# Expert gates spread by transfers, constant matmuls placed in TensorE's waits, the input in pieces and the output by halves

## What was changed

- The expansion matmuls `E1.c` of layer 1's feed-forward go. The 16 rows of gates are turned once, in fp32, copied out, stored to DRAM by SyncE and read back to five buffers of 128 rows, two experts each. The accumulation runs six steps behind instead of four, with eight hidden buffers instead of six.
- `keep_busy` issues matmuls of constants (bfloat16, 512 columns) whose result nobody reads, ahead of column turns (`FILL`), at the end of the three attentions, and at the head of layer 3's feed-forward.
- The input is loaded in four pieces, with a semaphore for each half; all loads but `ctxT` are issued by SyncE, and the large ones (`ctxV`, the 4 MB of layer 0's weights and what follows) only after the input and the small tables are there.
- Bias and eviction of `k1a` and `k1b` are ScalarE's, ahead of the first columns; their rotation goes from VectorE to GpSimd, behind layer 0's attention keys. The copy of layer 0's values goes from VectorE to ScalarE.
- In attention 1 the second half's queries and values are placed later, in attention 3 the queries too; the splits of layer 2's first weights are placed later on ScalarE and GpSimd.
- The last accumulation, the last additions and the store of the output go by halves.

```diff
-L1_LAG = 4
+L1_LAG = 6
+GATES_TURNED = 3
 TIE = 1e-37
+FILL = {(3, 0): 7, (4, 0): 16, (5, 0): 12, (6, 1): 13, (7, 0): 24}
...
-            if t == (i == 1) and i:
-                queries(i, 1)
+            if i == 1 and t == 1:
+                columns(2, 1)
             if i == 1 and t == 2:
+                job("q1a.1", 1, 1)
+                job("q1b.1", 1, 1)
+            if i == 1 and t == 5:
                 job("v1.1", 2, 4)
+            if i == 3 and t == 0:
+                queries(3, 1)
...
-        if c == L1_LAG - 1:
-            job("gt1", 1, 1)
-        if L1_LAG <= c < 8 + L1_LAG:
-            job(f"E1.{c - L1_LAG}", 2, 1)
+        if c == GATES_TURNED:
...
+        HID1 = HID + [PB[:, 0, :], PB[:, 1, :], gate_ring[:, 0, :], gate_ring[:, 1, :]]
+        GT1 = PB[0:16, 2, :]
+        flat_v1 = VX[1][:, :, :, :, :].rearrange("p b h j d -> p (b h j d)")
+        SPREAD1 = [flat_v1[:, 0:TOK], flat_v1[:, TOK:2 * TOK], OC[:, :], ON[:, :, :].rearrange("p t n -> p (t n)"),
+                   XT[0][:, :]]
...
+            for p in range(2):
+                for bb in range(2):
+                    at = 8 * bb + 4 * p
+                    sp.dma_start(X[64 * bb:64 * bb + 64, 4 * p:4 * p + 4, :],
+                                 io["x"][at:at + 4].rearrange("t s d -> s t d")).then_inc(ld_x[p], 16)
...
+            for p in range(2):
+                sp.wait_ge(ld_x[p], 32)
+            sp.wait_ge(ld_small, 48)
+            sp.dma_start(ctxV, io["ctxV"]).then_inc(ld_ctxV, 16)
+            sp.dma_start(stage[:, 0:L0W], io["w_l0"]).then_inc(ld_l0, 16)
+            sp.dma_start(rows[:, :], io["rows"].partition_broadcast(P)).then_inc(ld_rows, 16)
             sp.dma_start(wb[:, :], io["wb"]).then_inc(ld_wb, 16)
...
+            for bb in range(2):
+                sp.dma_start(maskI[64 * bb:64 * bb + 64, :, :],
+                             io["mask"][8 * bb:8 * bb + 8].rearrange("t q k -> q t k")).then_inc(ld_mask, 16)
+            for bb in range(2):
+                sp.dma_start(ctxR[64 * bb:64 * bb + 64, :, :],
+                             io["ctx"][8 * bb:8 * bb + 8].rearrange("t s d -> s t d")).then_inc(ld_ctxR, 16)
...
+            wait_read(sp, "gt1", 2)
+            sp.dma_start(kept_gates1[:, :], GT1).then_inc(l1_kept, 16)
+            sp.wait_ge(l1_kept, 16)
+            for c in range(8):
+                i = c % len(SPREAD1)
+                if c >= len(SPREAD1):
+                    sp.wait_ge(l1_gated, c - len(SPREAD1) + 1)
+                for j in range(2):
+                    sp.dma_start(SPREAD1[i][64 * j:64 * j + 64, :],
+                                 kept_gates1[2 * c + j, :].partition_broadcast(64)).then_inc(ld_spread1[i], 16)
...
-            sp.wait_ge(x_final, 1)
-            for bb in range(2):
-                sp.dma_start(io["y"][8 * bb:8 * bb + 8].rearrange("t s d -> s t d"), X[64 * bb:64 * bb + 64, :, :])\
-                    .then_inc(stored, 16)
-            sp.wait_ge(stored, 32)
+            for p in range(2):
+                sp.wait_ge(x_final, p + 1)
+                for bb in range(2):
+                    at = 8 * bb + 4 * p
+                    sp.dma_start(io["y"][at:at + 4].rearrange("t s d -> s t d"),
+                                 X[64 * bb:64 * bb + 64, 4 * p:4 * p + 4, :]).then_inc(stored, 16)
...
-            rsqrt(0)
             pool.wait_ge(ld_small, 48)
             settle(pool.tensor_tensor(headcol[:, :], const("headof")[:, 0:HP], const("headof")[:, HP:H], ALU.add))
             pool.wait_ge(ld_ctxT, 16)
             keys(0, 0)
+            rsqrt(0)
+            pool.wait_ge(xn_ready[1], 1)
             keys(0, 1)
             attention_keys(0)
+            by_key = lambda x: x.rearrange("p (b k) -> p b k", k=S)
+            wait_read(pool, "k1a", 2)
+            settle(pool.tensor_tensor(by_key(KT[:, :]), by_key(KT[:, :]), over(const("cos1"), 16), ALU.mult))
+            wait_read(pool, "k1b", 2)
+            settle(pool.tensor_tensor(by_key(KT2), by_key(KT2), over(const("sin1"), 16), ALU.mult))
...
+            wait_read(pool, "s2")
             split_qkv(0)
-            split_qkv(1)
             rsqrt(6)
...
+            split_qkv(1)
             def next_pair(hp):
...
-            act.dma_start(ctxV, io["ctxV"]).then_inc(ld_ctxV, 16)
-            act.dma_start(rows[:, :], io["rows"].partition_broadcast(P)).then_inc(ld_rows, 16)
-            for bb in range(2):
-                act.dma_start(maskI[64 * bb:64 * bb + 64, :, :],
-                              io["mask"][8 * bb:8 * bb + 8].rearrange("t q k -> q t k")).then_inc(ld_mask, 16)
-            act.dma_start(stage[:, 0:L0W], io["w_l0"]).then_inc(ld_l0, 16)
-            for bb in range(2):
-                act.dma_start(ctxR[64 * bb:64 * bb + 64, :, :],
-                              io["ctx"][8 * bb:8 * bb + 8].rearrange("t s d -> s t d")).then_inc(ld_ctxR, 16)
...
+            def second_keys(name, out, bias):
+
+                for p in range(2):
+                    wait_full(act, name, p + 1)
+                    act.activation(half(out, p), half(slot(name), p), ACT.Identity, bias=bias).then_inc(read(name), 1)
+
+            def first_values():
+
+                act.wait_ge(ld_ctxV, 16)
+                act.wait_ge(cleared, 8)
+                for j in range(2):
+                    r = slice(64 * j, 64 * j + 64)
+                    ins = act.activation(VX[0][r, :, :, j, 0:8], ctxV[r], ACT.Copy)
+                ins.then_inc(vx_ready, 1)
+
+            second_keys("k1a", KT, col("bk1"))
+            second_keys("k1b", KT2, col("bk1p"))
             columns(0)
...
-                if c == L1_LAG - 1:
-                    gate_columns("gt1", GT[:, :])
+                if c == GATES_TURNED:
+                    for p in range(2):
+                        wait_full(act, "gt1", p + 1)
+                        act.activation(half(GT1, p), half(slot("gt1"), p)[0:16], ACT.Copy).then_inc(read("gt1"), 1)
 
             load_table(ACT.Exp)
             wait_full(act, "U.8")
+            act.wait_ge(l1_gated, 4)
...
-            dve.wait_ge(ld_x, 32)
-            norm(0, X)
-            dve.wait_ge(ld_small, 48)
             for p in range(2):
-                rope1_cos("k1a", col("bk1"), KT, p)
+                dve.wait_ge(ld_x[p], 32)
+                stats_of(0, X, p)
             for p in range(2):
-                wait_read(dve, "k1a", p + 1)
-                rope1_sin("k1b", col("bk1p"), KT, big[:, 2, :], p, k_ready)
-            dve.wait_ge(ld_ctxV, 16)
-            dve.wait_ge(cleared, 8)
-            for j in range(2):
-                r = slice(64 * j, 64 * j + 64)
-                ins = dve.tensor_copy(VX[0][r, :, :, j, 0:8], ctxV[r])
-            ins.then_inc(vx_ready, 1)
+                scale(0, X, p)
...
-                if c >= 6:
-                    dve.wait_ge(acc_full, ACC_COUNT["l1"] + c - 5)
-                dve.tensor_tensor(HID1[c % 6], SG[c % 2], slot(f"U.{c}"), ALU.mult).then_inc(read(f"U.{c}"), 1)
+                if c >= 8:
+                    dve.wait_ge(acc_full, ACC_COUNT["l1"] + c - 7)
...
+                i = c % len(SPREAD1)
+                dve.wait_ge(ld_spread1[i], 32 * (c // len(SPREAD1) + 1))
                 wait_read(dve, f"U.{c}")
-                dve.tensor_tensor(HID1[c % 6], HID1[c % 6], slot(f"E1.{c}"), ALU.mult)\
-                    .then_inc(read(f"E1.{c}"), 1)
+                dve.tensor_tensor(HID1[c % 8], HID1[c % 8], SPREAD1[i], ALU.mult).then_inc(l1_gated, 1)
...
-            settle(dve.tensor_tensor(gates, gates, over(wsum, 16, 2), ALU.mult))
-            three_parts(gates, lambda i: G3[:, :, 16 * i:16 * i + 16], 16, rest)
+            dve.tensor_tensor(gates, gates, over(wsum, 16, 2), ALU.mult).then_inc(gates_ready, 1)
...
-                dve.tensor_tensor(A3[e % 2], A2[e % 6], SPREAD[i], ALU.mult).then_inc(l3_gated, 1)
+                if e < 15:
+                    dve.tensor_tensor(A3[e % 2], A2[e % 6], SPREAD[i], ALU.mult).then_inc(l3_gated, 1)
+                else:
+                    for p in range(2):
+                        dve.tensor_tensor(half(A3[e % 2], p), half(A2[e % 6], p), half(SPREAD[i], p), ALU.mult)\
...
+            def keep_busy(name, n):
+
+                s = take(pe, name)
+                for _ in range(n):
+                    pe.matmul(s[:, 0:512], sel[:, 0, :], sel[:, 0:4, :].rearrange("p k n -> p (k n)"), start=True, stop=True,
+                              skip_group_check=True)
...
+                keep_busy(name, FILL.get((n, p), 0))
...
+                    if t == T + 2:
+                        keep_busy({0: "x.1.0", 1: "ot1.1", 3: "ot3.1"}[i], 8)
...
-                        if u == 0:
-                            v[1]()
+                        if u in v[1]:
+                            v[1][u]()
...
+                      {1: lambda: rows_to_columns(2, 1), 2: second_half_queries,
+                       5: lambda: project_values(1, weight("wv1"), [1])})
...
```

(75 more changed lines are left out.)

31 lines of the change are left out of this document (13 added, 18 removed).

## The computation

```python
x = x + _L0_xattn_ref(_layernorm(x), ctx, ctx)             # causal, blocks of 64 tokens
x = x + _L0_ffn_ref(_layernorm(x), ...)                    # 8 experts over fixed slices of the tokens, gelu
x = x + _L1_xattn_ref(_layernorm(x), ctx, ctx, ...)        # rotary keys and queries
x = x + _L1_ffn_ref(_layernorm(x), ...)                    # 16 experts, the best 4 of them by gate, and 2 shared
x = x + _L2_xattn_ref(_layernorm(x), ctx, ctx)
x = x + _L2_ffn_ref(_layernorm(x), ...)                    # a gated attention over 8 experts per head, then an MLP
x = x + _L3_xattn_ref(ctx, _layernorm(x), mask, ...)       # masked
x = x + _L3_ffn_ref(_layernorm(x), ...)                    # each of 16 experts takes its best 32 tokens

def _L1_ffn_ref(...):
    scores = sigmoid(x @ w_gate.T)                         # ... top 4 of 16, normalized: combine[t, e]
    g = silu(einsum('th,efh->tef', x, w1_e)); u = einsum('th,efh->tef', x, w3_e)
    routed = einsum('tef,ehf,te->th', g * u, w2_e, combine)
```

## Where the time went without the edit

| | before |
|---|---|
| time, median of 3 runs | 685.27 us (684.52 to 685.34) |
| the profiled execution: time / span | 679.6 us / 677.7 us |
| TensorE matmuls busy | 573.1 us (85%) |
| VectorE busy | 485.7 us (72%) |
| GpSimd busy | 318.5 us (47%) |
| ScalarE busy | 234.3 us (35%) |
| granted TensorE clock, mean | 0.943 |

### Profiler output for the unedited kernel

The page is one execution under the profiler, slowest core; times in us unless marked ns, Lnnn a source line. Parts: engine busy times, 40 slices in busy tenths (PEclk is TensorE's granted clock), DMA queues, the critical chain, the costliest instruction groups (busy, mean ns, idle before and its releaser), DMA issues. The chain is left out here.

```text
span 677.7 us, 13338 instructions
## 1 busy us (share of the span) xinstructions
PE 573.1 (85%) x5481; PEld 453.7 (67%) x5481; DVE 485.7 (72%) x820; ACT 234.3 (35%) x425; POOL 318.5 (47%) x286
## 2 busy tenths in 40 slices
PE   3586969679965888899999999999997688779996
PEld 1244834457854466788888888888884524557886
DVE  2997288767466659879797888888664667576764
ACT  0264526633513334022130404040303139375540
POOL 5522244010022258979797979797806258100000
PEclk9887998969985899999999999999998979899999
DMA  9910060000000015989594959586804000008311
GB/s 276 323 23 1 1 245 1 3 0 1 1 0 1 15 17 163 230 176 253 118 261 108 270 114 248 133 219 152 211 13 187 0 1 2 2 3 310 126 63 31
DMA packets 25995, 72.92 MB, mean 108 GB/s; under 512 B 5632, under 2 KB 11504, under 8 KB 25328
## 3 DMA queue, kind: packets, MB, share of 16 engines
q1 hardware_dynamic: 23248, 65.24, 36.2%
q10 hardware_dynamic: 2688, 6.84, 3.3%
HBM read 66.76 MB, written 1.11 MB: 100 GB/s over the span
## 5 line engine op out<-in xcount | busy, mean ns | idle before, releaser
L1744 PEld LDWEIGHTS psum<-stage,big 128*128 128x128 f32 x1280 | 151.7, 192 | 6.8 <-issue 1.6
L1744 PE MATMUL psum<-stage,big 128*128 128x128 f32 x1280 | 154.9, 276 | 1.5 <-DVE big L1411 1.5
L629 POOL TENSOR_TENSOR rstd<-vareps,minus_half 128x4 f32<-128x4 f32 x22 | 23.2, 1054 | 174.8 <-DVE vareps L1027 174.8
L702 POOL TENSOR_TENSOR big<-big 128x512 f32<-128x512 f32 x43 | 55.2, 1283 | 6.5 <-DVE big L1398 6.4
L1398 DVE TENSOR_TENSOR big<-psum,big 128x1024 f32<-128x1024 f32 x43 | 52.4, 1220 | 6.0 <-PE psum L1603 5.4
L1601 PE MATMUL psum<-KX_r,ctxR_sb_r 128*128 128x512 f32 x128 | 54.4, 425 | 0.0
L1603 PE MATMUL psum<-KX_r,PT_r 128*128 128x512 f32 x128 | 50.5, 395 | 0.0
L1602 PE MATMUL psum<-stage_r,PT_r 128*128 128x512 f32 x128 | 50.1, 391 | 0.0
L881 ACT ACTIVATE KX_r<-stage 128x1280 fp32r<-128x1280 f32 x8 | 10.2, 1273 | 100.3 <-DMA stage<-in_w_l 100.3
L1601 PE MATMUL psum<-PT_r,stage_r 128*128 128x512 f32 x100 | 44.0, 440 | 1.0 <-DVE KX L1275 0.5
L933 ACT ACTIVATE PB<-PB,rsum 128x64 f32<-128x64 f32 x128 | 31.5, 335 | 37.4 <-DVE rsum L1390 37.4
(11 more groups left out here) (279 smaller groups left out, 1344.6 us busy)
## 6 DMA issues: line engine op xcount, KB each, us to landing
stage<-in_w_l SPq DMA_DIRECT2D x16, 512.0 KB, 6.2
gate_ring<-kept_outputs SPq DMA_DIRECT2D x32, 256.0 KB, 8.1
VX<-kept_outputs SPq DMA_DIRECT2D x32, 256.0 KB, 4.5
stage<-in_w_l ACTq DMA_DIRECT2D x1, 4224.0 KB, 31.7
OC<-kept_outputs SPq DMA_DIRECT2D x16, 256.0 KB, 9.5
XT<-kept_outputs SPq DMA_DIRECT2D x16, 256.0 KB, 8.6
small<-kept_outputs SPq DMA_DIRECT2D x16, 256.0 KB, 7.9
PB<-kept_outputs SPq DMA_DIRECT2D x16, 256.0 KB, 6.3
```

Of the source, the lines that this page charges most:

```text
L702: settle(pool.tensor_tensor(yb[:, :, 0:4, :], yb[:, :, 0:4, :], yb[:, :, 4:8, :], ALU.add))
L1744: ins = pe.matmul(ACC[:, 128 * t:128 * t + 128], x[:, 128 * t:128 * t + 128], w, start=first and t % 4 == 0, stop=True, skip_group_check=True)
```

## On the chip

The kernel now needs 3.0% less time.

The changed kernel takes 662.23 us (median of 4 executions, 661.09 to 663.15) against 685.31 us for the kernel before on the same chip: a ratio of 0.9698, with a 95% interval of 0.9653 to 0.9744, so 3.0% faster. The forecast was 666 us, 657 to 676.

What follows compares the result with a forecast made beforehand. It took transfers to bound the start and TensorE layer 1's feed-forward; gains of 7.5 (start), 4.5 (gates), 7 (clock), 1 (splits) and 1 (end), less 2 for delays, make 19 us: 685.3 becomes 666 us, 657 to 676 in 8 of 10.

Steps and rivals of the forecast that it cites:

- The start: Kernel start: input lands near 6 to 7 us, first scores near 16 instead of 23.8 us; 7 to 8 us gained.
- all on the path: Kernel start: the whole 7 to 8 us gained before the first scores was claimed to shorten the critical path.
- the loads and the rotations: Kernel start: input and small tables go ahead of large loads, rotations leave VectorE; together 7 to 8 us gained.
- The weight splits: Layer 2's first weights: moving their splits gives 1 us.
- The clock by constant matmuls: Constant matmuls keep the clock up: 3 us at 200 to 225 us, 2 at 133 to 147, 2 elsewhere; 2 us cost.
- The gates by transfers: Layer 1's feed-forward: gates through DRAM replace expansion matmuls, 3.5 us, plus 1 us of small waits; 4.5 us gained.
- The end: End of the kernel: storing the output by halves gives 1 us.
- The slower side: Whole kernel: clock stays low, constant matmuls delay real ones, perhaps 30 us on the path; about 692 us; slower: 0.04.

## Looking back

### Why the prediction was right in its sum and wrong in its parts

The time, 662.2 us against a forecast of 666, lies in the range of 657 to 676, and the change is faster as forecast. The main cause: two waits were taken off the path, at the start and in layer 2's plain attention. In the profiles the first scores come 8.6 us earlier, and layer 2's plain attention takes 18.4 us instead of 27.3 us, 8.9 us. With the old places of the weight splits alone put back into the changed kernel it took 8.4 us more; with the large loads alone put back, 14.7 us more; without any constant matmul 2.9 us more, which is not clear of the scatter. With the large loads alone moved in the kernel before, that kernel became 3.5 us faster. These do not add up to the gain, as the parts lean on one another. The changed kernel and these runs were timed apart; as ratios to the kernel before beside each, the first three would be about 11, 15 and 4 us.

- **The start.** Forecast: the input lands at 6 to 7 us, the first scores come near 16 us, and 7 to 8 us are gained, all on the path. Measured: 5.9 us, 15.2 us, and 8.6 us. Right, but not all of it stayed: at the next turn of rows, behind attention 0, 6.3 us were left. In the trace ScalarE copies layer 0's values for 2.3 us, at 22.5 us, ahead of the first eviction of turned probabilities, and VectorE waits 2.9 us at 29.2 us; the scores it waits for ran at a clock of 0.50, which is 0.9 us of that. That the copy is the cause of the rest was argued and not tried. So the step "all on the path" failed, and the size at the first scores was right.
- **What made the start.** The forecast named the loads and the rotations. With only the large loads moved in the kernel before, the first scores came at 18.8 us: the loads alone give 4.9 us of the 8.6. What was not seen is that GpSimd's keys lay over VectorE's scalings, eight of which took 5.6 us then and 2.1 us now; what this, the rotations and the input in pieces gave each was not measured. With the large loads put back in the changed kernel, a small table that landed at 13.6 us in the kernel before landed at 23.0 us, so the 14.7 us of that run are more than the order of loads gained.
- **The weight splits.** Forecast: 1 us, without a reason. This is the term that failed most. Back at their old places they cost 8.4 us: VectorE's four scalings take 3.7 us instead of 1.1 while GpSimd subtracts, the next norm's power waits 2.9 us behind the second subtraction, and the granted clock behind these longer waits is 0.70 and 0.55 instead of 1.00. The Trainium skill (SBUF — State Buffer, "Who interferes with whom") says that GpSimd and VectorE share one pair of ports, that `tensor_scalar` can take it, and that one of the two then blocks for the other's whole instruction. The traces come near it: 1.1 us of scalings and 2.9 us of subtraction one behind the other would be 4.0 us, and 3.7 us were measured, as the scalings had begun before the subtraction; the subtraction took 2.9 us with and without scalings beside it.
- **The clock by constant matmuls.** Forecast: 3 us in layer 2's attention, 2 us ahead of layer 1's feed-forward, 2 us elsewhere, less 2 us that they cost, 5 us in all. Without any of them the kernel took 2.9 us more (by the median; the profiles differ by 0.6 us). In layer 2's attention they were worth 4.6 us (23.0 against 18.4 us), more than forecast, for the clock went from between 0.50 and 0.62 to 1.00. Ahead of layer 1's feed-forward they gave little of the forecast 2 us: the way between its two turns took 5.2 us, against 5.6 us in the kernel before and 6.2 us without them, and the block's first 11.5 us still ran at 0.65. And 13 of them stood between the two turns of layer 2's MLP, which came 8.3 us apart instead of 4.0, since they waited 3.3 us for the turn's own PSUM slot and ran behind that wait; with these alone left out, the way across the MLP was 1.6 us shorter. The Trainium skill (TensorE: Matmul & The Clock Gate, "Part 1") calls the throttled state the default, which activity lifts; the clock of 1.00 with the matmuls and of 0.50 to 0.62 without them in layer 2's attention fits that. In the changed kernel it paid there, where the way runs through TensorE, and nowhere else by as much.
- **The gates by transfers.** Forecast: 4.5 us. In the profiles the block took 48.0 us instead of 49.4, only 1.4 us less. TensorE's busy time did fall, by 2.6 us (48.1 to 45.5), and the gates came in time, 10.7 us from their turn to the first multiplication where 8 us were forecast, with one wait of 0.7 us; but the block's first 11.5 us ran at a clock of 0.65, against 0.72 over 11.3 us before. Pairs of profiles with a like clock there give the term by itself, from the second turn ahead of the block to the first behind it. At 0.83 the old block took 53.0 us (the kernel before with only the loads moved), and at 0.82 the new one 50.8 us (the changed kernel without the 13 matmuls ahead of the MLP). At 0.70 they took 54.0 us (the kernel before, profiled once more) and 51.6 us (the changed kernel without constant matmuls). So the mechanism was right and the term was mis-sized: 2.1 to 2.4 us instead of 4.5.
- **The end.** Forecast: 1 us, by halves. From the last gating to the end of the span it took 8.4 us instead of 9.7, 1.4 us less: right.
- **The slower side.** The rival, 692 us, was that the clock stays low while the matmuls, at 0.4 us each, delay the real work. It did not happen: the mean clock rose from 0.943 to 0.969, and the 106 matmuls took 27 us in all, 0.25 us each. Its figure is not the sum of what it names either: 685.3 less 14 us for the gains other than the clock, plus 30 us on the path, is 701 us.

So the sum was close by luck: one large miss stood against three small ones. The splits were worth about 7 us more than said, the gates 2 us less, the matmuls about 2 us less, and the start kept 6.3 us of the 7.5. These terms overlap, since the splits' 8.4 us hold some of the clock's share too. And the measured side holds chance as well: 1.8 us of the 16.4 between the two profiles lie in layer 0's feed-forward, where the unchanged kernel took 11.9 us once and 10.1 us the other time, and of the 23.1 us between the medians 7 lie outside the profiles.

### What to carry to other kernels

Look for elementwise work of GpSimd that lies over a short VectorE step of a chain: the sign is one line of VectorE with two durations (3.7 and 1.1 us here), and the mend is to place that work behind a later event, which cost nothing that the profiles show here. Order loads by when their consumer needs them, small tables ahead of large weights, and reorder the consumers only together with the loads. Constant matmuls that hold the clock up are worth placing in a wait of TensorE on the critical way. They must be able to start when the wait starts: where they need the same PSUM slot as the work that waits, they stand behind the wait and delay it. Each place should be judged by itself.

### What the runs showed of the hardware

- VectorE's scalings of 128x128 fp32 in SBUF were held up by GpSimd's elementwise instructions: 1.1 us became 3.7 for four beside a subtraction of 128x1280, and 2.1 us became 5.6 for eight beside two multiplications of 128x1024.
- A table of 28 KB issued 1.3 us after a 4 MB load, from another engine's queue, landed 17.8 us after its issue (5.2 to 23.0 us). Issued 0.3 us after that load it took 9.3 us, and ahead of it 3.0 us.
- A wait of TensorE of 3.6 us was followed by matmuls at half speed (one 128x512 product of bfloat16 0.61 us instead of 0.39, eight fp32 products 1.9 us instead of 1.05), and the next two stretches, 16 and 5 us long, had a clock of 0.70 and 0.55.
- Sixteen constant products of 128x512 bfloat16 in a row took 3.6 us at a clock of 1.00, 0.23 us each.
